# A graph network kernel: GpSimd in place of VectorE for the low parts of two weights and one broadcast copy

## What was changed

GpSimd makes the low parts of wn and wc, each by a scaling in place and a subtraction, and the copy `p2_rep` of the first sort; VectorE no longer does. The low part of wn stands in GpSimd's program between the powers of the first norm and the clearing of the sums' buffer, that of wc ahead of the first gathers. The later waits on `w_low` are renumbered (two fewer), and those for the two weights go to semaphores of their own.

```diff
@@ gpsimd
             nc.gpsimd.memset(tp[:, :], 0.0).then_inc(consts, 1)
+            pool.wait_ge(p2_wanted, 1)
+            nc.gpsimd.tensor_copy(p2_rep[:, :, :], pay2[:, 0, :].unsqueeze(2).to_broadcast([EP, EC, REP])
+                                  ).then_inc(p2_made, 1)
+
+            def weight_low(of, to, high, k):
+                nc.gpsimd.tensor_scalar(of, of, S[:, k:k + 1], None, ALU.mult).then_inc(w_scaled, 1)
+                pool.wait_ge(w_scaled, 1 if k == WN else 2)
+                return nc.gpsimd.tensor_tensor(to, of, high, ALU.subtract)
+
             for c, (a, b) in enumerate(XCUT):
                 pool.wait_ge(var0, c + 1)
                 nc.gpsimd.tensor_tensor(lnsum[0:BR, 3, a:b], lnsum[0:BR, 2, a:b], minus_half[0:BR, 0:b - a], ALU.pow
                                         ).then_inc(pow0, 1)
+            pool.wait_ge(w_high, 1)
+            weight_low(wn_raw[:, :, :], WN_P[:, 1], WN_P[:, 0], WN).then_inc(wn_low, 1)
             pool.wait_ge(placed, 1)
             for b in range(NB):
                 nc.gpsimd.memset(ACC0[0:BR, b, :], 0.0).then_inc(acc_clear, 1)
+            pool.wait_ge(w_high, 3)
+            weight_low(wc_raw[:, :, :], WC_P[:, 1], WC_P[:, 0], WC).then_inc(wc_low, 1)
             for l in range(2):
                 pool.wait_ge(lists_ready, l + 1)
@@ scalar, before the first relation weight
-                        act.wait_ge(w_low, 3)
+                        act.wait_ge(wc_low, 1)
+                        act.wait_ge(w_low, 1)
@@ vector, rank_masks
-                    mark(V.tensor_copy(p2_rep[:, :, :], pay2[:, l, :].unsqueeze(2).to_broadcast([EP, EC, REP])))
+                    V.sem_inc(p2_wanted, 1)
@@ vector, sort_onehots
                 if n == 0:
                     dve.wait_ge(reps_made, l + 1)
+                    if l == 0:
+                        dve.wait_ge(p2_made, 1)
@@ vector, first sort
                 if n == 1:
                     var_0(1)
                     shift_0(0)
-                    weight_low(1, wn_raw[:, :, :], WN_P[:, 1], WN_P[:, 0], WN).then_inc(w_low, 1)
@@ vector, behind the first sort
-            weight_low(3, wc_raw[:, :, :], WC_P[:, 1], WC_P[:, 0], WC).then_inc(w_low, 1)
+            dve.wait_ge(w_high, 3)
             lists(0)
@@ tensor, first product with wn; alpha
-                        pe.wait_ge(w_low, 1)
+                        pe.wait_ge(wn_low, 1)
...
-                pe.wait_ge(w_low, 2)
+                pe.wait_ge(wc_low, 1)
```

More of the change, by code:

```diff
@@ L279, in build_gnn @@
         w_high, w_low = sem("w_high"), sem("w_low")
+        w_scaled, wn_low, wc_low, p2_wanted, p2_made = (sem(n) for n in ("w_scaled", "wn_low", "wc_low", "p2_wanted", "p2_made"))
         reps_wanted, reps_made = sem("reps_wanted"), sem("reps_made")
@@ L1016, in _ @@
                                    to[:, 0], REL + q).then_inc(w_low, 1)
-                        dve.wait_ge(w_low, 4 + q)
+                        dve.wait_ge(w_low, 2 + q)
                         V.sem_inc(raw_free[RAWS[n]], 1)
@@ L1149, in _ @@
                                    of[:, 1, k * h:k * h + k], of[:, 0, k * h:k * h + k], col).then_inc(w_low, 1)
-                        dve.wait_ge(w_low, 9 + q)
+                        dve.wait_ge(w_low, 7 + q)
                         V.sem_inc(raw_free[0], 1)
@@ L1271, in alpha @@
                 if b == 0:
-                    pe.wait_ge(w_low, 3)
+                    pe.wait_ge(w_low, 1)
                 mul(bank, SEL[:, 0, :], BIAS[:, :], start=False, stop=True).then_inc(mm_ready, 1)
@@ L1301, in _ @@
                         if j == 0:
-                            pe.wait_ge(w_low, 4 + m)
+                            pe.wait_ge(w_low, 2 + m)
                     bank = mm[u % 2][0:BR, :]
@@ L1327, in _ @@
                         if g == 0:
-                            pe.wait_ge(w_low, 10)
+                            pe.wait_ge(w_low, 8)
                     bank = mm_bank(u)[:, 0:nodes]
@@ L1343, in _ @@
                             pe.wait_ge(perm_free, 2)
-                            pe.wait_ge(w_low, 12)
+                            pe.wait_ge(w_low, 10)
                     if a == 0:
```

## What the kernel has to compute

```python
h = relu(layernorm(x))
x = x + (h @ wc + segment_mean((h @ wn)[dst], src) + bias)       # layer 0
h = relu(layernorm(x))
# layer 1
msg = (einsum('nd,rdf->nrf', h, rel_W) + rel_b)[src, edge_type]
agg = segment_sum(msg, dst) / max(deg, 1)
x1  = layer_norm(h + h @ self_W + self_b + agg, ln1_w, ln1_b)
f   = gelu(x1 @ W1 + b1) @ W2 + b2
x   = x + layer_norm(x1 + f, ln2_w, ln2_b)
```

## The kernel as it stood

| | |
|---|---|
| time, median of 3 runs | 764.79 us (761.39 to 765.11) |
| profiled execution, its own time | 759.54 us |
| its span in the profile | 757.5 us |
| busy, share of the span: TensorE matmuls | 80% |
| VectorE | 69% |
| GpSimd | 55% |
| ScalarE | 33% |
| chain that ended last: TensorE | 54% |
| VectorE | 14% |
| GpSimd | 5% |

### Profiler output for the unedited kernel

How to read it: one execution, slowest core, us unless ns; L and a number is a source line. 1 busy time by engine, 2 the same in 40 slices (tenths; PEclk the granted TensorE clock), 3 DMA queues, 4 the chain that set the end, 5 groups by cost and what they waited for, 6 DMA issues and landing times.

```text
span 757.5 us, 11014 instructions
## 1 busy us (share of the span) xinstructions
PE 608.2 (80%) x3730; PEld 415.5 (55%) x3730; DVE 520.6 (69%) x984; ACT 250.9 (33%) x558; POOL 419.2 (55%) x421
## 2 busy tenths in 40 slices
PE   0379889858989998899999956466878769798885
PEld 0267666535656675666666633234545546575664
DVE  7998889995667766776676334663655766667875
ACT  4886552101563352324331211111301301423323
POOL 0400018876776665666662047777767767776611
PEclk9899999978999998999999975758889989989999
DMA  8335347565697585666665547776566667666610
GB/s 209 107 113 164 102 161 242 191 221 175 188 293 245 173 270 197 194 197 203 210 197 133 171 146 248 236 226 193 163 171 194 188 175 197 190 168 183 173 33 28
DMA packets 52100, 137.67 MB, mean 182 GB/s; under 512 B 9507, under 2 KB 9882, under 8 KB 52046
## 3 DMA queue, kind: packets, MB, share of 16 engines
q0 software_dynamic: 29440, 96.49, 43.4%
q1 hardware_dynamic: 22606, 40.49, 16.9%
HBM read 121.59 MB, written 15.36 MB: 181 GB/s over the span
## 4 chain that ended last, share of the span: by engine, by line
PE 54%; DVE 14%; issue 12%; DMA 6%; ACT 5%; POOL 5%; another core or an unknown queue 1%; DVEq 1%; SPq 1%; POOLq 0%; ACTq 0%
PE mm L1170 24%; PE pair L1170 18%; PE perm_ps L1170 11%; POOL rows L423 5%; DVE ACC L843 3%; DMA XA<-in_x_dram 2%; DMA rows<-message_table,gidx 2%; DMA raw<-in_L_gnn_rel_W_dram 1%; ACT paid L456 1%; ACT raw L448 1%; ACT H L475 1%; DMA rows<-beta_table,gidx 1%; DVE msg_out L1066 1%; DVE stats L853 1%
## 5 line engine op out<-in xcount | busy, mean ns | idle before, releaser
L423 POOL DMA_INDIRECT rows<-beta_table,gidx x184 | 198.1, 1076 | 160.5 <-DVEq L806 70.9
L1170 PE MATMUL pair<-rows,onehot 128*125 128x512 f16 x736 | 228.6, 429 | 62.3 <-issue 27.3
L423 POOL DMA_INDIRECT rows<-message_table,gidx x184 | 189.1, 1028 | 97.1 <-issue 43.1
L843 DVE TENSOR_TENSOR ACC<-ACC,pair 125x513 f32 x184 | 126.6, 688 | 139.7 <-PE pair L1170 85.6
L1170 PEld LDWEIGHTS pair<-rows,onehot 128*125 128x125 f16 x736 | 87.5, 151 | 111.5 <-issue 62.4
L1170 PE MATMUL mm<-REL_W,h1T 128*125 128x512 f16 x480 | 121.7, 393 | 12.9 <-DVE h1T L1058 7.1
L456 ACT ACTIVATE paid<-tileh,pay 125x96 f16<-125x96 f16 x240 | 67.8, 362 | 111.5 <-DVE tileh L786 97.8
L1170 PEld LDWEIGHTS mm<-REL_W,h1T 128*125 128x125 f16 x480 | 62.1, 140 | 49.4 <-issue 7.7
L1170 PE MATMUL perm_ps<-paid,plain 125*128 125x192 f16 x680 | 67.9, 257 | 16.4 <-ACT paid L456 11.8
L1170 PEld LDWEIGHTS pair<-ones,onehot 128*125 128x125 f16 x368 | 55.7, 151 | 36.2 <-issue 11.8
L1170 PE MATMUL mm<-xT,W_P 128*128 128x125 f16 (+1 forms) x672 | 64.8, 249 | 12.5 <-DVE xT L1155 5.8
(11 more groups left out here) (195 smaller groups left out, 692.7 us busy)
## 6 DMA issues: line engine op xcount, KB each, us to landing
message_table<-msg_out SPq DMA_DIRECT2D x40, 224.0 KB
raw<-in_L_gnn_rel_W_dram SPq DMA_DIRECT2D x8, 1024.0 KB, 11.2
raw<-in_L_gnn_W_dram SPq DMA_DIRECT2D x8, 1024.0 KB
rows<-beta_table,gidx POOLq DMA_INDIRECT x184
rows<-message_table,gidx POOLq DMA_INDIRECT x184
XA<-in_x_dram SPq DMA_DIRECT2D x2, 1120.0 KB
beta_table<-beta_out SPq DMA_DIRECT2D x10, 224.0 KB
out_dram<-ob SPq DMA_DIRECT2D x10, 224.0 KB
```

Source lines behind the costliest of these rows:

```text
L423: nc.gpsimd.indirect_dma_start(rows[:, n % RING, :], None, tables[l], bass.IndirectOffsetOnAxis(gidx[:, l, t:t + 1], 0)).then_inc(row_in[n ...
L843: V.tensor_tensor(a, a, pair[n % 2][0:BR, 0:D + 1].unsqueeze(1), ALU.add).then_inc(added, 1)
L1170: return nc.tensor.matmul(*a, **k)
```

## On the chip

Run time went up by 0.70%.

The changed kernel took 769.05 us (median of 18 runs, 764.28 to 773.52), the kernel before in the same series 763.77 us (18 runs, 760.91 to 766.7): a ratio of 1.0070, 95% interval 1.0051 to 1.0089. It is slower by about 5.3 us.

A forecast was written before the change was run, and what follows sets the result against it. It took the first sort's chain between VectorE, ScalarE and TensorE, and the handover to the first gathers, as where the change acts. Sum: 764.8 + 1.5 (sort) + 2 (first gather) = 768.3 us; range 762 to 775.

The forecast's parts named there:

- the two costs that it named: First sort: VectorE held beside GpSimd's low part of wn, +1.5 us; handover to the gathers: first gather late, +2 us.
- The gain of 1.4 us in the sort: First sort: ScalarE's second set of relus waited 1.37 us for VectorE, so at most 1.4 us to gain.
- A weight costs some 6.3 us: GpSimd's low part of one weight: a memset-like pass of 2.1 us, the two-input subtract counted double, some 6.3 us.
- VectorE held in the sort: Beside GpSimd's low part of wn: 4 us net lost if held throughout, 1.4 us kept if not; +1.5 taken.
- half a hold: First sort, wn: +1.5 us taken in between VectorE held for the whole 6.3 us and not held.
- 0.9 us late, 2 us with interference: Handover: wc's low part ends near 111.2 us, first gather 0.9 us late, 2 if VectorE's last sort operations interfere.
- The copy of the payload: First sort: moving the copy off VectorE gives nothing, as it lies in a stretch waiting for the load of x.

## Review

### Why the prediction was right, and which of its terms were off

The prediction was 768.3 us, slower by half a per cent; the kernel measured 769.05 us against 763.77, slower by 0.70% (0.51 to 0.89). The direction and the two costs that it named hold. The sizes inside it do not all hold, and one way of costing was not in it.

**Main cause of the measured outcome.** GpSimd makes the low part of wc just where everybody waits for it. VectorE's 2.34 us for it (the scaled weight minus its high fp16 part) lay in the shadow of TensorE's last sort step; GpSimd's 5.44 + 4.05 us begin when ScalarE's high part is done and end 3.3 us after the lists of rows are ready. With the low part of wc alone on GpSimd the kernel measured 1.0058 (1.0017 to 1.0098) of the kernel before, against 1.0070 (1.0051 to 1.0089) for the whole change and 1.0016 (0.9984 to 1.0048) with that of wn alone. Its interval overlaps both others, so it is the main cause by the middles. In that kernel the first gather is 4.5 us and the first product with wc 5.3 us later behind ScalarE's high part than before, and the first gathered sum 6.8 us. With the gathers alone late, by idle fills on GpSimd, the kernel measured 1.0050 (1.0015 to 1.0084). With VectorE making its own low part later, so that the products with wc came late and the gathers did not, it measured 1.0034 (1.0007 to 1.0061); part of that can be VectorE's 2.35 us, which no longer lay in a wait. Which delay weighs more is not settled: the intervals overlap.

The lateness is not the whole of it. With GpSimd filling where it had read (the low parts then hold zeros), the handover from the sort to the gathers was as late (first gathered sum 23.15 us behind the start of ScalarE's high part, 23.26 in the changed kernel, 16.43 before), but no VectorE operation was held, and the kernel measured 1.0005 (0.9971 to 1.0039): late handover and freed sort together came out even. So GpSimd's reads, which hold VectorE, are the second cause. How the 0.70% divides between lateness and hold was not sized.

**The gain of 1.4 us in the sort** came: ScalarE's relus ran without their gap of 1.37 us. It did not last: soon after, ScalarE waited 5.28 us for the held VectorE.

**"A weight costs some 6.3 us" was the step that failed.** It took the price of a GpSimd memset, 2.1 us for 2048 elements, for the scaling and double that for the subtraction. Its row (ten fills of 514 elements in 4.73 us) gives 1.9 us, and a fill of that size took 1.85. The scaling in place took 5.44 and 5.82 us, the subtraction 4.05 and 4.25, so a weight 9.5 to 10.1 us: the pass that was off is the one with one input, by a factor of over 2.5. The Trainium skill ("GPSIMD Engine Reference", section 3.1) gives 4.5 us for an add of two fp32 inputs of 2048 elements; the subtraction here, with one fp32 and one fp16 input, came out a little below.

**VectorE held in the sort** was given +1.5 us, between no hold and a full one. The hold was nearly full: VectorE lost 7.3 us in two operations beside GpSimd's 10.1, against 2.34 spared, TensorE waited 8.57 us for the second of them instead of 4.36, and the sort reached its end some 4 us late. With wn alone on GpSimd only 1.2 us (from 1.2 gained to 3.6 lost) were left at the end, so the number was near, by luck: the reason given for it, half a hold, did not hold, and later stages took up part of what the full one cost. With GpSimd writing where it had read, every VectorE operation kept its length (1.22 us where the reads made it 4.68): the hold comes from GpSimd's reads. Where later stages take up a delay the traces narrow down only so far. Over all traces but the changed kernel's, the first gathered sums lie 10.9 us apart (119.36 to 130.22 us), the last block's sum of the first layer 4.3 us (414.10 to 418.42), so much is made good in between. The changed kernel's one trace has that last sum at 426.46 us; it is of an execution of 772.59 us, near the slowest (773.52) of this kernel. Finer than that, one trace per kernel does not tell: up to the sort's end, traces of kernels that are alike so far differ by up to 4.5 us.

**"0.9 us late, 2 us with interference" for the first gather** was mis-sized: counted from ScalarE's high part the gather came 4.5 us later. The interference also ran the other way round: not VectorE got in GpSimd's way, but GpSimd held VectorE's last sort operation (2.76 us instead of 0.26), and the sort's last matmul came some 1 us later. The prediction looked at the gathers alone; TensorE's products with wc wait for the same instruction, and were not in it. TensorE idled 3.87 us, then ran the first product in 5.20 us instead of 2.75 (4.01 in a second trace of the kernel before), at a lower granted clock: over the 30 us from the start of ScalarE's high part 0.77 of the upper level of 2.4 GHz (a mean over it and the lower one, 1.2 GHz), instead of 0.94 and 0.88 in two traces of the kernel before. It was 0.77 too with wc alone on GpSimd and with VectorE's own low part made later, 0.94 with wn alone and 0.89 with only the gathers late. The sum still came out, because the 6.8 us lost at the first gathered sum did not all reach the end: with wc alone 4.4 us did (1.3 to 7.4), where 2 us were forecast. The agreement in the sum is thus in part luck.

**The copy of the payload**, given nothing, gave nothing: GpSimd's copy held VectorE's scan, 4.85 us instead of 3.70, for more than the 0.87 us saved.

### What to carry to other kernels

Before work moves to a slower engine, look at what ended last after the old instruction: a 2.34 us operation that its engine does while waiting for another is free, and the same result nearly 6 us later (11.7 us instead of 6.0 behind the start of ScalarE's high part), on the engine whose next instructions are awaited, is not. List every reader of the moved result and everything behind it in the new engine's program order, and price both. An engine does not become free by giving work to GpSimd if GpSimd's reads then hold it: here, in the sort, 2.34 us were given away and 7.3 us lost.

### What the runs showed of the hardware

A GpSimd operation that reads SBUF held VectorE operations with two SBUF inputs: 1.22 us became 4.68, 0.55 became 4.42, 0.26 became 2.76, 0.74 became 3.75, and a scan of 3.70 us became 4.85 beside a copy of 1.32 us. GpSimd fills held none: the first four beside 7.39 us of fills took 1.22, 0.55, 0.26 and 0.74 us. On GpSimd the one-input scaling of 128x2048 fp32 in place (5.44 and 5.82 us) took longer than the two-input subtraction to fp16 (4.05 and 4.25 us), and a fill of that size 1.85 us. VectorE was let go before the scaling's record ended: its 0.26 us operation finished at 115.11 us, the scaling at 116.73.
